# Graph attention on one core: two pieces in flight on each load queue, the first piece prepared in halves, and ScalarE scaling the first eight chunks of xj

**Trace summary.** The page is one execution under the profiler, slowest core; times in us unless marked ns, Lnnn a source line. Parts: engine busy times, 40 slices in busy tenths (PEclk is TensorE's granted clock), DMA queues, the critical chain, the costliest instruction groups (busy, mean ns, idle before and its releaser), DMA issues.

```text
span 270.8 us, 5249 instructions
## 1 busy us (share of the span) xinstructions
PE 248.3 (92%) x2113; PEld 242.0 (89%) x2113; DVE 237.9 (88%) x377; ACT 168.8 (62%) x239; POOL 37.6 (14%) x78
## 2 busy tenths in 40 slices
PE   4794974999999999999999999999999999999980
PEld 4534974999999999999999999999999999999980
DVE  0889926899999999999999999999999999999352
ACT  0677467986579669874995399519960998044010
POOL 3000000000033002300420032003300330033022
PEclk9998995999999999999999999999999999999997
DMA  6999999999999999999999999999999510001001
GB/s 175 328 348 348 338 247 348 348 347 349 348 348 348 362 349 347 360 352 348 348 344 348 350 314 312 352 349 291 259 345 349 165 42 1 2 0 41 1 1 42
DMA packets 70362, 71.73 MB, mean 265 GB/s; under 512 B 2992, under 2 KB 68784, under 8 KB 70336
## 3 DMA queue, kind: packets, MB, share of 16 engines
q1 hardware_dynamic: 34624, 34.67, 41.9%
q10 hardware_dynamic: 34624, 34.67, 41.8%
q0 software_dynamic: 1088, 2.03, 2.7%
HBM read 69.27 MB, written 2.10 MB: 264 GB/s over the span
## 4 chain that ended last, share of the span: by engine, by line
PE 83%; DMA 5%; ACTq 3%; DVE 3%; ACT 2%; SPq 2%; issue 1%; POOL 1%; DVEq 0%
PE psum L720 82%; DMA adj_in<-in_adj_dram 5%; ACTq L234 3%; SPq L220 1%; DVE mask_bytes L525 1%; POOL out_dram L242 1%; DVE weights L612 1%; ACT mask_bytes L371 1%; ACT L371 0%; DVE mask_t L520 0%; DVE xj L530 0%; PE psum L705 0%; ACT x_raw L429 0%; SPq L234 0%; ACT q_row L351 0%
## 5 line engine op out<-in xcount | busy, mean ns | idle before, releaser
L720 PEld LDWEIGHTS psum<-xj,weights 128*128 128x128 f32 x2048 | 232.5, 194 | 11.1 <-DVE weights L612 5.8
L720 PE MATMUL psum<-xj,weights 128*128 128x129 f32 x2048 | 232.8, 277 | 9.6 <-DVE weights L612 9.6
L612 DVE SCALAR_TENSOR_TENSOR weights<-q_row,r_j,mask_t 128x512 f32<-128x512 f32 x256 | 172.9, 741 | 2.5
L371 ACT ACTIVATE mask_bytes<-adj_in,sig_bias 128x4096 uint8<-128x4096 int32 x30 | 110.6, 3700 | 17.3 <-issue 14.8
L520 DVE STREAM_TRANSPOSE mask_t<-mask_bytes 128x1024 uint32<-128x1024 uint32 x32 | 39.6, 1238 | 8.1 <-ACT mask_bytes L371 8.1
L379 ACT ACTIVATE x_raw<-x_raw 128x128 f32<-128x128 f32 x28 | 8.3, 297 | 35.8 <-DVE x_raw L557 31.7
L297 POOL TENSOR_SCALAR neg_mean<-total 128x4 f32<-128x4 f32 x7 | 2.9, 416 | 178.5 <-ACT x_raw L379 178.5
L306 POOL DMA_DIRECT2D out_dram<-x_raw x28 | 14.5, 522 | 20.7 <-ACT x_raw L393 20.5
L386 ACT ACTIVATE unused<-x_raw,neg_mean 128x128 f32<-128x128 f32 x28 | 10.9, 390 | 3.8 <-POOL neg_mean L297 3.8
L393 ACT ACTIVATE x_raw<-x_raw,offset,rstd 128x128 f32<-128x128 f32 x28 | 11.5, 479 | 2.3 <-POOL offset L303 2.3
L492 DVE TENSOR_TENSOR adj_in<-x_raw,attn_j 128x1024 f32<-128x1024 f32 x4 | 4.8, 1220 | 8.0 <-DMA attn_j<-in_L_gnn_attn_dram 7.1
(11 more groups left out here) (56 smaller groups left out, 57.7 us busy)
## 6 DMA issues: line engine op xcount, KB each, us to landing
adj_in<-in_adj_dram SPq DMA_DIRECT2D x64, 512.0 KB, 14.0
adj_in<-in_adj_dram ACTq DMA_DIRECT2D x64, 512.0 KB, 15.4
out_dram<-x_raw POOLq DMA_DIRECT2D x28, 64.0 KB, 5.4
x_raw<-in_x_dram ACTq DMA_DIRECT2D x8, 128.0 KB, 6.3
x_raw<-in_x_dram SPq DMA_DIRECT2D x8, 128.0 KB, 5.2
out_dram<-x_raw POOLq DMA_DIRECT2D x4, 32.0 KB, 1.9
attn_j<-in_L_gnn_attn_dram POOLq DMA_DIRECT2D x1, 64.0 KB, 5.8
out_dram<-x_raw SPq DMA_DIRECT2D x4, 16.0 KB, 2.0
```

The source lines that it names most:

```text
L371: nc.scalar.activation(mask_bytes[:, g % BYTE_SLOTS, :, :, :], adj_in[:, g % ADJ_SLOTS, :, :, :], ACT.Sigmoid, bias=sig_bias[:], scale=200 ...
L612: nc.vector.scalar_tensor_tensor(weights[:, slot_of(n, c), :], q_row[:, n * BANK:(n + 1) * BANK], r_j[:, c:c + 1], mask_t[:, (n * PIECES + ...
L720: return nc.tensor.matmul(banks[(n * K + t) % 8][:, 0:D1], weights[:, slot_of(n, c), t * P:(t + 1) * P], xj[:, c, 0:D1], start=(c == 0), s ...
```

**Old kernel.**

| | before |
|---|---|
| device time, median of three runs | 273.58 us |
| profiled execution, its own time | 272.54 us |
| its span | 270.8 us |
| PE busy | 248.3 us (92%) |
| DVE busy | 237.9 us (88%) |
| ACT busy | 168.8 us (62%) |
| HBM read | 69.27 MB |
| wait of the first `mask_bytes` step for its load | 0.55 us, it starts at 18.20 us |
| PE idle before L720 for weights | 9.6 us in 2 waits |
| DVE idle before the transpose L520 for ACT's bytes | 8.1 us in 2 waits, the longest 6.97 us |
| one s_i piece on ACT (L351) | 0.68 us |
| Exp of q for one piece, for seven pieces (L357) | 0.63 us, 3.19 us |
| chunk of weights on DVE, eight in a row (L612) | 5.35 us |
| transpose of a piece on DVE (L520) | 1.24 us |
| table load of ACT ahead of the third piece (L371) | 1.28 us, it starts at 37.65 us |

**Reference program.**

```python
s_i = emb @ attn[:d]
s_j = emb @ attn[d:]
e = jax.nn.leaky_relu(s_i + s_j.T, negative_slope=0.2)
e = e + jnp.where(adj > 0, 0.0, -1e9)
alpha = jax.nn.softmax(e, axis=1)
x = _layernorm(x + alpha @ emb)
```

**Change tried.** No load of a piece is issued before the piece two ahead of it has landed. ScalarE's loads move to other places of its stream: that of piece 2 stood among the copies of x^T and now stands behind the second s_i piece, and later ones follow the conversion of piece g for g + 2 (before: g + 4). The first piece is converted and transposed in two halves of four chunks, the second one after three chunks of weights. ScalarE, not VectorE, scales the first eight chunks of xj, and the next eight come behind q. The s_i pieces are taken in the order 0, 3, 1, 2, 4 to 7, and TensorE makes the eighth ahead of the loop; its first product waits for four s_i pieces rather than three.

```diff
+    SECOND_HALF_AT = 2
-    S_I_LATE_AT = 5
+    S_I_ORDER = [0, 3, 1, 2, 4, 5, 6, 7]
+    IN_FLIGHT = 2
...
         def load_piece(queue, quadrants, g):
+            if g >= IN_FLIGHT:
+                landed = g - IN_FLIGHT
+                queue.wait_ge(adj_loaded[landed % ADJ_SLOTS], 16 * Q * (landed // ADJ_SLOTS + 1))
...
-                if m in (1, 5):
-                    load_piece(act, HIGH_HALF, 1 + m // 4)
+                if m == 1:
+                    load_piece(act, HIGH_HALF, 1)
...
-                if g - 1 + ADJ_SLOTS < ALL_PIECES:
-                    load_piece(act, HIGH_HALF, g - 1 + ADJ_SLOTS)
+                if g + IN_FLIGHT < ALL_PIECES:
+                    load_piece(act, HIGH_HALF, g + IN_FLIGHT)
...
             s_i_piece(0)
             q_factors(0, 1)
-            s_i_piece(1)
-            s_i_piece(2)
-            scale_xj(1)
-            load_piece(act, HIGH_HALF, PROD_SLOT)
-            for rb in range(3, RB):
+            scale_xj(0)
+            s_i_piece(S_I_ORDER[1])
+            load_piece(act, HIGH_HALF, 2)
+            for rb in S_I_ORDER[2:]:
                 s_i_piece(rb)
             q_factors(1, RB)
-            load_piece(act, HIGH_HALF, XT_SLOT)
-            load_piece(act, HIGH_HALF, ADJ_SLOTS)
+            load_piece(act, HIGH_HALF, 3)
+            scale_xj(1)
...
-            first_to_bytes(0)
-            dve.wait_ge(factors_ready, 1)
-            nc.vector.tensor_tensor(xj[:, 0:SC, 0:D], x_raw[:, 0:SC, :], d_j[:, 0:SC].unsqueeze(2).broadcast_to([P, SC, D]),
-                                    ALU.mult).then_inc(first_xj_scaled, 1)
-            turn(0)
+            def first_part(f):
+
+                part = slice(f * P, (f + 1) * P)
+                src = mask_bytes[:, 0, :, :, part].bitcast(u32).rearrange("p k r w -> p (k r) w")
+                dst = mask_t[:, 0, f, :, :].rearrange("p i k -> p (i k)").bitcast(u32).rearrange("p (r a) -> p r a", a=B)
+                bytes_of_part = nc.vector.tensor_scalar(mask_bytes[:, 0, :, :, part], adj_in[:, 0, :, :, part], 0.0, None,
+                                                        ALU.is_gt)
+                if f == 0:
+                    bytes_of_part.then_inc(half_bytes_ready, 1)
+                    dve.wait_ge(half_bytes_ready, 1)
+                    nc.vector.transpose(dst, src).then_inc(half_mask_ready, 1)
+                else:
+                    bytes_of_part.then_inc(first_bytes_ready, 1)
+                    dve.wait_ge(first_bytes_ready, 1)
+                    nc.vector.transpose(dst, src).then_inc(mask_ready, 1)
+
+            dve.wait_ge(adj_loaded[0], 16 * Q)
+            first_part(0)
...
+                    if n == 0 and c == SECOND_HALF_AT:
+                        first_part(1)
...
-                    pe.wait_ge(s_i_ready, S_I_BANK.index(bank) + 1)
+                    pe.wait_ge(s_i_ready, S_I_ORDER.index(S_I_BANK.index(bank)) + 1)
...
-            for rb in range(4, RB - 1):
+            for rb in range(4, RB):
                 s_i_piece(rb)
...
-                    if n == 0 and c == S_I_LATE_AT:
-                        s_i_piece(RB - 1)
                     if n == 0 and c % PC == 0:
-                        if c == 0:
-                            pe.wait_ge(first_xj_scaled, 1)
-                        else:
-                            pe.wait_ge(xj_scaled, c // PC)
+                        pe.wait_ge(xj_scaled, c // PC + 1)
                     pe.wait_ge(weights_ready, n * CHUNKS + c + 1)
                     if c == 0:
                         if n == 0:
-                            pe.wait_ge(s_i_ready, 3)
+                            pe.wait_ge(s_i_ready, 4)
```

More of the change, by code:

```diff
@@ L152, in gat_kernel @@
         first_bytes_ready = sem("first_bytes_ready")
+        half_bytes_ready = sem("half_bytes_ready")
+        half_mask_ready = sem("half_mask_ready")
         row_max_ready = sem("row_max_ready")
@@ L159, in gat_kernel @@
         q_ready = sem("q_ready")
-        first_xj_scaled = sem("first_xj_scaled")
         xj_scaled = sem("xj_scaled")
@@ L620, in _ @@
                     g = n * PIECES + c // PC
-                    if c % PC == 0:
+                    if n == 0 and c == 0:
+                        dve.wait_ge(half_mask_ready, 1)
+                    elif c % PC == 0 or n == 0 and c == K:
                         dve.wait_ge(mask_ready, g + 1)
```

**Forecast.** TensorE's products were taken to bind: start near 24.3 us, 229 us for 2048 records, 2.1 us cold start and about 0.6 us waits end them at 256 us, against 261.1. Predicted 268.5 us, between 266.8 and 271.6 us.

**Outcome.** The kernel now needs 3.0% less time.

The changed kernel takes 267.55 us in the median of four executions (265.13 to 271.0), against 273.81 us before (272.63 to 274.32). The ratio is 0.970 with a 95% interval of 0.9642 to 0.9758. Two of the four executions (269.37 and 271.0 us) count as disturbed: they are in the median, but not in the ratio.

The account below looks back on a forecast made before the run.

Parts of the forecast that it names:

- both causes: ScalarE ahead of converting piece 2: 5.44 us idle for the eighth s_i product and 5.82 us issuing four transfers both go.
- Its reason for the second: ScalarE's four transfer issues, 5.82 us into a full queue: with two pieces in flight they should no longer block.
- The first product: TensorE's start: near 24.3 us, 0.5 us later than before, with ScalarE coming last there.
- The halves of the first piece: VectorE has three chunks ready by 24.3 us, which buys nothing since ScalarE comes last there.
- The conversion of piece 2: On ScalarE: starts near 33.5 us and takes 3.71 us, so weights for chunk 16 stand at about 40.4 us.
- The stop: TensorE's stop of 5.6 us, placed ahead of chunk 16 and caused by ScalarE, was to go.
- 2048 records take 229 us: TensorE's products without a stop, from 64 records in about 7.15 us at full clock.
- The 5.1 us: Total gain forecast, of 273.58 us: products end at 256 us against 261.1 us, and the tail stays.
- The slow clock after the start: TensorE's cold start: costs 2.1 us, 44 records where about 63 fit.
- The waits: Small waits of TensorE among the products: about 0.6 us in the sum.
- A piece lands every 6 us at 348 GB/s: Loads issued with less lead should keep up, since a piece is used up in 7.2 us.
- The feared way to a slower kernel: ScalarE's loads wait for landings, high halves come late, TensorE stops several times for bytes: 276 us; slower had chance 0.06.

**Why the prediction was right in direction and too small in size.**

**The main cause** is that ScalarE comes to the conversion of the third piece at 32.63 us rather than at 38.94 us, so that TensorE's stop of 5.62 us ahead of chunk 14 shrinks to 0.20 us, and with it goes the slow clock that followed. Two things stood in series in ScalarE's stream before: a wait of 5.44 us for the eighth s_i product, and 5.82 us of issuing four transfers. The second left ScalarE idle for 2.68 us, since the Exp of 3.19 us ran meanwhile. With the loads put back alone the kernel took 271.66 us, 0.7% faster than before and no more; with the s_i order put back alone it took 269.36 us (ratio 0.981); with neither put back the ratio is 0.970. In the stop the parts do not add up: it was 5.54 us with the loads put back, 2.96 us with the s_i order put back and 0.20 us with neither. The prediction named both causes and forecast that both would go: right. Its reason for the second, that two pieces in flight keep the queue open, was not what counted, as a run told of at the end of this part shows.

The products leave the chain 6.85 us earlier. By the two traces that is 5.0 us of stop and early waits, 0.7 us for the eighth s_i product, which no longer interrupts the products, 1.1 us less of slow clock at the start, and 0.5 us later on (1.76 us of slow clock are gone, 1.2 us of waits are new), less 0.5 us for the later first product (rounded, so they add to 6.8).

**The first product** was forecast at 24.3 us, with the fourth of ScalarE's s_i pieces coming last, and it came at 24.24 us. The match is luck, since it came by another path. ScalarE's fourth s_i piece was done near 23.4 us, each piece in a row taking 0.59 us. TensorE was by then still at the eighth s_i product, which now stands directly ahead of the first product of the loop: it started at 22.40 us, behind ScalarE's second s_i piece, and ran at the slow clock, 2.04 us rather than 1.1. In the trace with three pieces in flight that product ran at full clock, and the first product of the loop came 5.52 us behind ScalarE's first s_i piece, against 6.22 us here. **The halves of the first piece** were forecast to buy nothing. In a trace of the kernel with the piece done whole, the first product came 6.22 us behind ScalarE's first s_i piece, and with halves also 6.22 us. That part was right, though for the reason just given and not because ScalarE came last. Whether ScalarE or VectorE should scale the first eight chunks of xj, which puts 2.44 us ahead of ScalarE's conversion, was not tried alone.

**The conversion of piece 2** was forecast near 33.5 us and came at 32.63 us. Seven s_i pieces in a row took 4.11 us, 0.59 us each rather than the 0.68 us that I took; the trace before already had four in a row in 2.39 us. The stop was forecast ahead of chunk 16; it was ahead of chunk 14, where VectorE's transpose stands. I expected a stop of 1 to 2.5 us in the run with the loads put back, and it was 5.54 us. The two chunks of that slip are 1.8 us of the difference; TensorE also came there about 0.9 us sooner than I took, and went on 0.6 us later.

**The step that failed is the sum: "2048 records take 229 us", set against 261.1 us.** That mark is where the chain of waits leaves the products, 16 records ahead of the last one: behind chunk 14 stand 1936 records, and the chain counts 1920 of them. To the same mark there are 2032 records, or 227.2 us at 0.1118 us, so the term was 1.8 us too large. With 2032 records, 24.3 + 227.2 + 2.1 + 0.6 gives 254.2 us, and 254.26 us was measured; the forecast was 256 us. The 5.1 us should have been 6.9 us. The measured ratio of 0.970 makes 265.6 us of 273.81 us, below the lower end of the forecast range, 266.8 us; the median of all four executions, 267.55 us, lies within it. Of the 8.2 us of gain that this makes, about 1.2 us is not in the two traces at all, as the profiled execution before was one of its faster ones (272.54 us against a median of 273.81 us), and the range had made no room for that.

**The other terms held in sum only, and that too is luck.** The slow clock after the start was put at 2.1 us and cost the products about 0.9 us: 112 records took 14.07 us (24.24 to 38.31), of which 12.5 us is work and 0.6 us waits. The clock was already at its lower level, 1.2 GHz, when the eighth s_i product ran at 22.40 us, after TensorE had waited 2.82 us, so part of the slow stretch fell on that product. The granted clock was 0.50 between 23 and 25 us and 1.00 again from 26 us. In the trace with three pieces in flight the slow stretch came behind the first product, and there 112 records took 15.08 us, of which 0.5 us is waits: about 2.1 us of slow clock, as forecast. The Trainium skill, in "TensorE: Matmul & The Clock Gate", Part 1, has the clock at 1.2 or 2.4 GHz by how busy the engine has been recently; the traces agree. A stop of 2.96 us left the granted clock at 1.00, one of 5.54 us was followed by 0.67, and there the 1920 records took 217.67 us rather than 214.73 us. The waits were put at 0.6 us and came to 1.9 us: 0.6 us early and about 1.25 us later on (1920 records in 215.95 us from 38.31 to 254.26, against 214.7).

**"A piece lands every 6 us at 348 GB/s" was wrong.** With ScalarE issuing only the load of piece g + 2 when g has landed, the rate fell to 305 GB/s and two pieces took 13.2 to 14.9 us, about what TensorE needs for them. The conclusion, that the loads keep up, held narrowly: VectorE waited 8.4 us for bytes, and lost its lead, but TensorE only the 1.25 us. With three pieces in flight the rate was 345 GB/s and the late loss gone, yet the ratio was 0.9703, the same; in its trace the first 112 records took 1.0 us longer than here. The feared way to a slower kernel, with TensorE stopping several times for bytes and 276 us, did not come.

**The place of the issues against the limit to two.** With the wait for a landing taken out and the new places kept, the kernel took 265.16 us (ratio 0.968), and ScalarE's two issues took 1.29 us, as with the limit. So the limit itself buys nothing that shows; the place of the issues does. What counts is how long ScalarE stands idle behind them ahead of the conversion: 2.68 us before, 4.25 us with the loads put back, nothing in the changed kernel, and 0.33 us with three pieces in flight, where four issues took 5.75 us beside work that ScalarE already had. The Trainium skill, in "DMA: Bandwidth & Descriptors", section "Issuing engines are not separate DMA queues", says that issuing costs a sequencer a time that "is usually small relative to the DMA itself". That agrees with the 0.6 us of an issue into an open queue here, whose transfer lands 12.4 us later in the median. It does not hold once issues block, where a single one took 2.9 us or more of ScalarE's stream; there the measurement decides.

**What to carry to other kernels.**

Where an engine that computes also issues loads, read its issue lines as work: ahead of an instruction that others wait for, put no more issues than go through while the engine still has work in hand, and move the rest behind it. Price an issue by the idle time behind it, not by its own length. When two waits stand in series in front of one instruction, undoing one can leave the stop behind it almost whole (5.54 of 5.62 us here), so cost them together by the start of that instruction. When a sum is set against a mark in the chain, count the work to that same mark: the last instructions of an engine need not lie ahead of it. And when a forecast time comes true, look whether it came by the path that was forecast.

**What the runs showed of the hardware.**

- An issue of a 512 KB transfer on ScalarE's queue took 0.59 to 0.9 us while little was outstanding, and 2.8 to 3.6 us once issues blocked. An instruction that ScalarE had already taken ran on meanwhile, and the next one stood behind the issue (4.25 us of idle time ahead of the table load with the loads put back, 0.33 us where an Exp and eight scalings covered the issues).
- Reaching less far ahead lowered the rate of the loads by 12% (345 GB/s with three pieces in flight to 305 GB/s with two, between 60 and 200 us) while the share of time that the DMA engines count as busy stayed at 1.10 to 1.11. It was as low (302 GB/s, in an execution of 268.24 us) without the limit but with ScalarE's short lead, so SyncE's lead does not make up for it. Why it falls so far was not tried further.
- The four kernels in which ScalarE issues only two pieces ahead spread widely from execution to execution (265.1 to 271.0, 267.2 to 280.0, 264.9 to 269.6 and 263.7 to 268.2 us), the two changed ones with a longer lead hardly (271.1 to 272.0 and 264.6 to 265.5 us); the kernel before, with a longer lead too, lay between 271.8 and 274.9 us. The median of all executions is 264.82 us with three pieces in flight and 267.55 us with two. What makes the spread was not traced.
